# The experts' output product from two-piece operands

**Trace summary.** How to read it: one execution, slowest core, us unless ns; L and a number is a source line. 1 busy time by engine, 2 the same in 40 slices (tenths; PEclk the granted TensorE clock), 3 DMA queues, 4 the chain that set the end, 5 groups by cost and what they waited for, 6 DMA issues and landing times. The chain is left out here.

```text
span 1596.9 us, 30523 instructions
## 1 busy us (share of the span) xinstructions
PE 1447.8 (91%) x9786; PEld 1009.0 (63%) x9787; DVE 924.3 (58%) x2170; ACT 795.5 (50%) x1625; POOL 666.9 (42%) x708
## 2 busy tenths in 40 slices
PE   3799999999968999979999999999845999999997
PEld 2455555566537888855555655565334888888886
DVE  3677677776716777648787787777441323333332
ACT  1266566655634555425666566566512444444442
POOL 4245454454212334354547666663431323323332
PEclk9799999999988999979999999999867999999999
DMA  7532333233122454433334433443492333233331
GB/s 130 154 102 91 101 101 94 84 101 100 49 61 89 134 183 152 139 125 112 101 98 131 133 117 121 128 134 103 171 377 68 52 49 50 48 49 52 50 51 22
DMA packets 175109, 168.09 MB, mean 105 GB/s; under 512 B 48528, under 2 KB 159504, under 8 KB 173968
## 3 DMA queue, kind: packets, MB, share of 16 engines
q1 hardware_dynamic: 151712, 131.65, 27.6%
q0 software_dynamic: 13296, 17.09, 6.2%
q10 hardware_dynamic: 9984, 17.85, 3.3%
HBM read 101.53 MB, written 65.87 MB: 105 GB/s over the span
## 5 line engine op out<-in xcount | busy, mean ns | idle before, releaser
L1005 DVE TENSOR_REDUCE self_maxes<-self_row 128x1 f32<-128x384 f32 (+3 forms) x352 | 214.2, 637 | 98.3 <-PE self_row L507 96.8
L1005 DVE TENSOR_REDUCE ffn_maxes<-ffn_row 128x1 f32<-128x384 f32 (+3 forms) x352 | 216.0, 636 | 85.6 <-PE ffn_row L507 84.7
L684 ACT ACTIVATE self_probs<-self_key 128x512 f32<-128x512 f32 (+1 forms) x352 | 185.6, 558 | 96.2 <-PE self_key L519 92.5
L684 ACT ACTIVATE ffn_probs<-ffn_key 128x512 f32<-128x512 f32 (+1 forms) x352 | 186.2, 558 | 93.4 <-PE ffn_key L519 89.9
L1758 POOL DMA_INDIRECT out_dram<-y_sb,expert_meta x71 | 114.8, 1617 | 275.7 <-DVE y_sb L1850 181.9
L1126 POOL TENSOR_SCALAR_AFFINE_SELECT self_probs<-self_probs 128x512 f32<-128x512 f32 x128 | 80.5, 635 | 161.6 <-ACT self_probs L684 161.5
L504 PE MATMUL self_row<-k_rows,self_q_rows 96*128 96x384 bf16 (+3 forms) x512 | 131.5, 309 | 16.4 <-DMA k_rows<-self_parts 12.6
L1817 ACT ACTIVATE y_sb<-expert_ht 128x512 f32<-128x512 f32 x71 | 42.4, 597 | 201.2 <-PE expert_ht L1780 201.2
L504 PE MATMUL ffn_row<-k_rows,ffn_q_rows 96*128 96x384 bf16 (+3 forms) x512 | 131.3, 309 | 12.1 <-DVE ffn_maxes L1005 9.2
L1806 PE MATMUL expert_out<-x_sb,y_sb 128*128 x568 | 134.2, 379 | 0.8 <-ACT y_sb L1817 0.8
L519 PE MATMUL ffn_key<-ffn_q_rows,k_rows 98*128 98x256 bf16 (+3 forms) x512 | 127.7, 302 | 5.3 <-DMA ffn_q_rows<-ffn_max 3.7
(11 more groups left out here) (329 smaller groups left out, 3358.6 us busy)
## 6 DMA issues: line engine op xcount, KB each, us to landing
split_weights<-y_sb SPq DMA_DIRECT2D x64, 256.0 KB, 2.6
hidden_w<-split_weights ACTq DMA_DIRECT2D x8, 2048.0 KB
self_q_rows<-self_parts SPq DMA_DIRECT2D x192, 64.0 KB, 2.3
k_rows<-self_parts SPq DMA_DIRECT2D x192, 64.0 KB, 2.2
ffn_q_rows<-ffn_parts SPq DMA_DIRECT2D x192, 64.0 KB, 2.3
k_rows<-ffn_parts SPq DMA_DIRECT2D x192, 64.0 KB, 2.2
y_sb<-sorted_rows SPq DMA_DIRECT2D x71, 128.0 KB, 2.1
y_sb<-in_L_ffn_w_dram SPq DMA_DIRECT2D x32, 256.0 KB, 3.3
```

The source lines that it names most:

```text
L684: act.activation(probs[g % 2][:, at:at + len(heads) * n], key_ps[(u + g) % 2][:, 0:len(heads) * n], ACT.Exp, scale=DK ** -0.5).then_inc(ex ...
L1005: dve.tensor_reduce(maxes[g % 2][:, heads[0]:heads[-1] + 1, qt], row_ps[step % ROW_BANKS][:, 0:len(heads) * n].rearrange("p (h n) -> p h n ...
```

**Starting point.**

| what | before |
|---|---|
| median of 3 runs | 1598.29 us (1594.14 to 1599.64) |
| the profiled execution | 1598.64 us, span 1596.9 us |
| mean granted TensorE clock | 0.957 |
| TensorE matmul busy | 1447.8 us, 91% of the span |
| VectorE, ScalarE, GpSimd busy | 924.3, 795.5, 666.9 us |
| from 1200 us to the end: TensorE, VectorE, ScalarE, GpSimd busy | 371.26, 113.75, 159.77, 115.86 of 397 us |

**Computes.**

```python
weight = jnp.sum(jax.nn.one_hot(topk_idx, EXPERTS, dtype=xf.dtype) * topk_probs[..., None], axis=1)
h = jax.nn.silu(jnp.einsum('td,edh->eth', xf, w1)) * jnp.einsum('td,edh->eth', xf, w2)
out_e = jnp.einsum('eth,ehd->etd', h, w3)
out = jnp.einsum('etd,te->td', out_e, weight)
```

**Modification.**

- The output product takes both operands in two pieces: twelve products of fp32r pieces stand for four whole fp32 products. VectorE makes the low piece of the transposed hidden rows.
- The pieces of w3 are made in cross attention with those of w1 and w2: 48 chunks in 32 slots, where 32 were. They are loaded later, high ones into the memory of x, low ones into that of y.
- In cross attention GpSimd takes slot 0's chunk ahead of its bias addition, and the next layer's statistics and norm on VectorE go one tile per slot.
- In the expert stage the buffers of rows, hidden rows and transposed hidden rows become single, the scaled rows stay in PSUM, and TensorE and VectorE read the expert's number into registers ahead of the step's waits.

```diff
-    (1, 7): [("top_at", -2, None)],
+    (1, 7): [("top_at", -2, None), ("w3_low", -3, None)],
...
+                def load_low(e):
+
+                    for i in range(2):
+                        wait_apart(sp, scattered[i], (e + 2 - i) // 2 * 2 * TT * 16, passed["sp"])
+                    sp.dma_start(route["out_w"][1][:, e].bitcast(F32).rearrange("p c n -> p (c n)"),
+                                 out_split_dram[e, :, 1]).then_inc(low_in, 16)
...
-                                    sp.dma_start(x_sb[:, tiles(b), :], w["w3"][b].rearrange("(c p) n -> p c n", p=P)).then_inc(expert_in, 16)
+                                    sp.dma_start(route["out_w"][0][:, b].bitcast(F32).rearrange("p c n -> p (c n)"),
+                                                 out_split_dram[b, :, 0]).then_inc(expert_in, 16)
+                                elif job == "w3_low":
+                                    load_low(b)
...
+                    load_low(NSEQ - 1)
...
+NEXT_STATS, NEXT_MEAN, NEXT_NORM = ((2, 2), (2, 3), (3, 2), (3, 3)), (4, 2), ((5, 2), (5, 3), (6, 2), (6, 3))
...
-        CHUNKS = 2 * E_N * KC
-        assert CHUNKS == NSEQ * TT
+        PER_EXPERT = 2 * KC + 2
+        CHUNKS = PER_EXPERT * E_N
+
+        def chunks_upto(slot):
+
+            return slot + slot // 2
+
+        assert chunks_upto(NSEQ * TT) == CHUNKS
+
+        def chunks_of(slot):
+            return range(chunks_upto(slot), chunks_upto(slot + 1))
+
+        def chunk_at(n):
+
+            e, i = divmod(n, PER_EXPERT)
+            if i < 2 * KC:
+                return w_hidden[i // KC][e, i % KC * P:(i % KC + 1) * P, :], [split_dram[e, :, k, i // KC, i % KC, :] for k in range(2)]
+            half = i - 2 * KC
+            return (w_out[e, half * 2 * P:(half + 1) * 2 * P, :].rearrange("(c p) d -> p c d", p=P),
+                    [out_split_dram[e, :, k, half * HID:(half + 1) * HID] for k in range(2)])
...
-                        if score:
-                            n = c * TT + qt
+                        for n in chunks_of(c * TT + qt) if score else ():
...
-                        if (c, qt) == (4, 3):
-                            next_stats()
-                        if (c, qt) == (5, 3):
-                            next_norm()
-
-                def next_stats():
-
-                    dve.wait_ge(out_free, TT)
-                    for t in range(TT):
-                        ins = dve.bn_stats(next_stat[:, t, :], x_sb[:, t, :])
-                    ins.then_inc(ahead_steps, 1)
-                    dve.wait_ge(ahead_steps, 1)
+                        if (c, qt) in NEXT_STATS:
+                            next_stats(NEXT_STATS.index((c, qt)))
+                        if (c, qt) == NEXT_MEAN:
+                            next_mean()
+                        if (c, qt) in NEXT_NORM:
+                            next_norm(NEXT_NORM.index((c, qt)))
...
+                def next_norm(t):
+
+                    if t == 0:
+                        dve.wait_ge(ahead_powers, 1)
+                    dve.tensor_scalar(y_sb[:, t, 0:D], x_sb[:, t, :], next_mv[:, t, 0:1], next_root[:, t:t + 1],
+                                      ALU.subtract, ALU.mult).then_inc(ahead_steps, 1)
...
-                        pool.wait_ge(ln_steps, (b + 1) * 4)
-                        xs = x_sb[:, bass.ds(b * TT, TT), :]
-                        pool.tensor_tensor(xs, xs, bv_row[:].unsqueeze(1).to_broadcast([P, TT, D]), ALU.add).then_inc(bias_added, 1)
-                    if runs(kind, 0):
-                        for qt in range(TT):
-                            n = c * TT + qt
-                            pool.wait_ge(whole_high, n + 1)
-                            pool.tensor_tensor(halves[n % 2][1], whole[n % 2], halves[n % 2][0], ALU.subtract).then_inc(whole_low, 1)
-                            if (c, qt) == (4, 3):
+                    for qt in range(TT):
+                        if qt == 1 and runs(kind, 1):
+
+                            pool.wait_ge(ln_steps, (b + 1) * 4)
+                            xs = x_sb[:, bass.ds(b * TT, TT), :]
+                            pool.tensor_tensor(xs, xs, bv_row[:].unsqueeze(1).to_broadcast([P, TT, D]), ALU.add).then_inc(bias_added, 1)
+                        if runs(kind, 0):
+                            for n in chunks_of(c * TT + qt):
+                                pool.wait_ge(whole_high, n + 1)
+                                pool.tensor_tensor(halves[n % 2][1], whole[n % 2], halves[n % 2][0], ALU.subtract).then_inc(whole_low, 1)
...
-        rows, rows_t32, hidden_t = two(1, D), two(KC, P), two(HC, P)
-        silu, hidden, result = two(1, HID), two(1, HID), two(1, D)
-        rows, silu, hidden, result = ([b[:, 0] for b in bufs] for bufs in (rows, silu, hidden, result))
+        rows = y_sb[:].rearrange("p t d -> p (t d)")[:, NT * D:NT * D + D]
+        hidden = route["over"].again().take("expert_hidden", [P, HID])
         rows_t = [sb(f"rows_t_{part}", [P, KC, P], F32R) for part in ("hi", "lo")]
+        hidden_t = [mem.take(f"expert_hidden_t_{part}", [P, HC, P], F32R) for part in ("hi", "lo")]
+        result = sb("result", [P, D])
+        w3 = route["out_w"]
...
+        turned_rows = turn_ps[0][:, KC * P:2 * KC * P].rearrange("p (c n) -> p c n", c=KC)
...
-                    if not isinstance(j, int) or j + 2 <= MT - 1:
+                    if not isinstance(j, int) or j + 1 <= MT - 1:
 
                         sp.wait_ge(turned, j + 1)
-                        load(j + 2, k)
+                        load(j + 1, 1 - k)
...
+                    e_hid, e_out = (expert(tile) if tile is not None else None for tile in (hid, out))
...
-                        wait(pe, rows_t_done, turn)
+                        wait(pe, rows_low, turn)
...
-                        e = expert(out)
                         pe.wait_ge(ht_done, out + 1)
-
+                        if isinstance(out, int) and out == 0:
+
+                            pe.wait_ge(route["low_in"], E_N * 16)
                         for hc in range(HC):
-                            mm = pe.matmul(out_ps[k][:, 0:D], hidden_t[k][:, hc, :], w3[:, e, hc, :], start=(hc == 0), stop=(hc == HC - 1))
+                            for x, y in SPLIT:
+                                mm = pe.matmul(out_ps[k][:, 0:D], hidden_t[x][:, hc, :], w3[y][:, e_out, hc, :], start=(hc == 0 and x == y),
+                                               stop=(hc == HC - 1 and x == 1))
                         mm.then_inc(out_full, 1)
...
-                        act.activation(hidden_t[k].rearrange("p c n -> p (c n)"), ht_ps[0][:], ACT.Copy).then_inc(ht_done, 1)
+                        act.activation(hidden_t[0][:].rearrange("p c n -> p (c n)"), ht_ps[0][:], ACT.Copy).then_inc(ht_high, 1)
...
+                    if out is not None:
+                        dve.wait_ge(ht_high, out + 1)
+                        dve.tensor_tensor(hidden_t[1][:].rearrange("p c n -> p (c n)"), ht_ps[0][:],
+                                          hidden_t[0][:].rearrange("p c n -> p (c n)"), ALU.subtract).then_inc(ht_done, 1)
...
+                        e = dve.value_load(tile_expert[0:1, bass.ds(out, 1)], min_val=0, max_val=E_N - 1)
                         dve.wait_ge(out_full, out + 1)
 
                         wait(dve, stored[k], (out - k) * 8)
                         dve.wait_ge(meta_in[m], (out - m) * 4 + 16)
-                        e = dve.value_load(tile_expert[0:1, bass.ds(out, 1)], min_val=0, max_val=E_N - 1)
-                        dve.tensor_scalar(result[k], out_ps[k][:, 0:D], meta[m][:, bass.ds(e + 1, 1)], None, ALU.mult).then_inc(result_done, 1)
+                        dve.tensor_scalar(result[k][:], out_ps[k][:, 0:D], meta[m][:, bass.ds(e + 1, 1)], None, ALU.mult).then_inc(result_done, 1)
...
+        route["out_w"] = [nc.alloc_sbuf_tensor_at(f"out_w_{part}", [P, E_N, HC, D], F32R, offset=at)
+                          for part, at in (("hi", SBUF_START), ("lo", SBUF_START + NT * D * 4))]
```

More of the change, by code:

```diff
@@ L346, in attention_phase @@
             sorted_dram, expert_in, split_dram = route["sorted_dram"], route["in"], route["split_dram"]
+            out_split_dram, low_in = route["out_split_dram"], route["low_in"]
             MADE_ALL = 4
@@ L1223, with cross_phase @@
 CROSS_STEPS = 3
-def cross_phase(nc, mem, rest, consts, x_sb, y_sb, w, ctx_dram, past_sems, w_hidden, split_dram, route, w_next):
+NEXT_STATS, NEXT_MEAN, NEXT_NORM = ((2, 2), (2, 3), (3, 2), (3, 3)), (4, 2), ((5, 2), (5, 3), (6, 2), (6, 3))
+def cross_phase(nc, mem, rest, consts, x_sb, y_sb, w, ctx_dram, past_sems, w_hidden, w_out, split_dram, out_split_dram, route, w_next):
     ident, minus_half = consts["ident"], consts["minus_half"]
@@ L1321, in load_whole @@
                     wait(sp, whole_low, n - 1)
-                    sp.dma_start(whole[n % 2], w_hidden[n // KC % 2][n // (2 * KC), n % KC * P:(n % KC + 1) * P, :]).then_inc(whole_in[n % 2], 16)
+                    src = chunk_at(n)[0]
```

(90 more changed lines are left out.)

5 lines of the change are left out of this document (2 added, 3 removed).

**Effect.** Run time went down by 0.89%.

| | before | after |
|---|---|---|
| median | 1598.47 us | 1584.26 us (1579.61 to 1585.49) |
| ratio | | 0.9911, 95% interval 0.9888 to 0.9935 |
| the profiled execution, its span | 1598.64 us, 1596.9 us | 1579.61 us, 1577.9 us |
| TensorE matmul busy, mean granted clock | 1447.8 us, 0.957 | 1418.9 us, 0.960 |
| VectorE busy | 924.3 us | 977.7 us |

The kernel became faster by 14.2 us, against the forecast of 21 us. The profiled execution is the fastest of the four, so its span fell by more than the median, 19.0 us.

The account below looks back on a forecast made before the run. The prediction took the expert stage to be bound by TensorE and summed 1598.3 - 20.6 (output product) - 1 (tail) - 2 (norm) + 2 (waits) = 1577 us, 8 times in 10 between 1569 and 1587.

Parts of the forecast that it names:

- The expert stage: From about 1213 us to the end: twelve passes replace eight in the output product, 0.29 us less per tile, 20.6 us in all.
- The price of a pass: Output product: passes start 0.12 us apart, as in cross attention, so twelve take 1.44 us against 1.73 us before.
- something else might fill the gap: Expert stage: asked whether another wait replaces the saving; the gated product, ending about 0.8 us into the output product, stays covered.
- spreading the norm: Cross attention: the next layer's norm, one 2.34 us VectorE block, spread out with the statistics should give back about 2 us.
- at the two joints: An allowance of 1 to 2 us for waits, entered as 2 us added; the prediction does not say which joints.
- the sixteen more chunks: Cross attention: sixteen more pieces to split, 1.27 us each, about 20 us on GpSimd, taken as mostly idle there.
- The tail: End of the kernel: reading VectorE's register first shortens its 1.95 us "issue" wait, helping only here, by about 1 us.
- The strongest way to end slower: Expert stage: register reads ahead of TensorE's transposes, about 1 us exposed per tile, add 48 us, about 1646 us; slower 0.06.

**Why the prediction was right.**

The kernel became faster because the output product of the experts takes twelve passes of two-piece operands in 1.42 us instead of eight full-precision passes in 1.73 us, on the engine that sets the pace of that stage (before, TensorE was busy for all 340 us from 1240 to 1580). With the product alone put back to whole operands the kernel took 1598.27 us, 1.0031 times the kernel before, and the period of a tile went back from 4.81 to 5.12 us. Direction and range were right (1577 us forecast, 1569 to 1587; 1584.26 us measured), and the mechanism was right. The gain was 14.2 of 21 us, mainly because one term, the waits in cross attention, had the wrong size.

- The expert stage was to give 20.6 us, by 71 tiles of 0.29 us read from passes of the same form in cross attention. It gave 22.0 us. The price of a pass was right (1.42 us for twelve, 1.44 forecast). With the product whole and the rest of the change left, only 17.0 us of the 22.0 went away. The reason is the turn of the loop of four tiles: it cost the kernel before about 0.25 us, the kernel with the whole product and the other edits nothing, and the changed kernel again 0.2 us or more. So the passes do not give their whole 70 x 0.31 us, and the other 5.0 us come from the rest of the stage's edits, which the forecast gave nothing. That the total came so near is in part luck: what the passes did not give and what the other edits gave are about the same.
- That something else might fill the gap was to be ruled out by the gated product, which ends under the output product. It does, 0.6 us before it is needed.
- The sum put cross attention at nothing: 2 us given by spreading the norm, against 1 to 2 us allowed for waits "at the two joints". The waits are the term that was mis-sized. With w3's chunks left out the stretch was 10.7 us shorter and the ratio 0.9853 instead of 0.9911, so the chunks cost 10.7 us; with what the other edits gave, the stretch became 7.3 us longer. The forecast set the sixteen more chunks against GpSimd's idle time; but what runs out is the round trip of two buffers. At the stage's end a chunk's buffer came round in 5.93 us, a chunk every 2.97 us, with the softmax behind it in ScalarE's queue. ScalarE waited 39.4 us for loads in all. Much of that replaced other waits, and 6.3 of the net 7.3 us arose behind the last score product. With a third buffer and all chunks the stretch was 6.6 us shorter in its profile, though the whole time did not show it (ratio 0.9902), so this mechanism is less firmly shown than the price of the chunks. The spread of the norm gave 3.8 us in the profile, where 2 were forecast.
- The tail was to give 1 us by VectorE's earlier register read. From the last transpose to the end it took 12.1 us before; six profiles with the early read have 11.5 to 11.9 us and a seventh 13.4 us. At most 0.6 us is there, and with one profile of the kernel before nothing is shown.
- Not in the forecast: the stage's start became 2.2 us longer. The second tile's rows are loaded into the one buffer only when the first have been transposed, and this load, 2.06 us, now stands in the chain of waits between the transposes of the two tiles.
- The strongest way to end slower, both reads of the expert's number into registers exposed on TensorE for 1 us a tile, did not come. TensorE's weight loads waited 3.6 us at "issue" in 15 places, about 0.24 us each and all ahead of the transposes. Reading late instead, in the same kernel, made the stage 3.6 us longer.

Left open: whether the early reads alone took the turns of the loop away where the product was whole (the single buffers, the rows in PSUM and VectorE's read were left in there as well), and what the order of GpSimd's bias gives, which was not tried alone.

**What to carry to other kernels.**

Work that is moved to an idle engine still has a rate of its own: count the round trip of its buffers (load, copy, subtraction, stores, next load) divided by their number, and set it against the shortest slots, not against the engine's busy share. Here a chunk could follow the last every 2.97 us, and six chunks shared the last four slots, which had taken about 3.4 us each: of the 10.7 us that the added chunks cost, 6.9 lay there, behind the last score product, and 3.8 in the longer stretch ahead of it. If one of the steps sits in the queue of an engine on the critical path, that engine waits with it. When a saving on an engine without gaps is smaller than its price times its count, look at the turns of the loop: here they took 0.2 to 0.3 us more with the product of 1.42 us, and nothing more with that of 1.73 us.

**What the runs showed of the hardware.**

- Pieces of 128x128 by 256 columns (fp32r) start 1.42 / 12 = 0.118 us apart, and those of 512 columns 1.38 / 6 = 0.23 us, at a granted clock of 1.0 (from 1240 to 1565 us). The page "TensorE: Matmul & The Clock Gate" of the Trainium skill, section "Back-to-back issue gap", gives N / 2.4 + 2.5 ns for an isolated pass, about 216 ns for 512 columns, and 131 ns as sustained; the 230 ns here lie 14 ns above the first and far above the second.
- The turn of a loop of four tiles costs TensorE 0.2 to 0.3 us or nothing: a tile takes 5.35 to 5.40 us there against 5.12 us in the kernel before, 5.12 us throughout when the expert's number is read into registers ahead of the step's waits and the product is the whole one of 1.73 us, and mostly 5.03 to 5.08 us against 4.81 us with these early reads and the product of 1.42 us.
